# Where the input is split and where the output bias is added in a fused decoder layer

### Which function is being tuned?

```python
def _L0_attn_ref(x, W_Q, b_Q, W_K, b_K, W_V, b_V, W_O, b_O):   # x: 8 x 256 x 256, 16 heads of 128
    Q = jnp.einsum('btc,ncd->btnd', x, W_Q) + b_Q
    K = jnp.einsum('btc,ncd->btnd', x, W_K) + b_K
    V = jnp.einsum('btc,ncd->btnd', x, W_V) + b_V
    Q, K = _apply_rope(Q, cos, sin), _apply_rope(K, cos, sin)
    scores = jnp.einsum('bqnd,bknd->bnqk', Q, K) / math.sqrt(d_head)
    probs = jax.nn.softmax(jnp.where(causal, scores, -jnp.inf), axis=-1)
    z = jnp.einsum('bnqk,bknd->bqnd', probs, V)
    return jnp.einsum('bqnd,ndm->bqm', z, W_O) + b_O
...
x = _layernorm(x + _L0_attn_ref(x, ...), axis=-1)
x = _layernorm(x + _L0_xattn_ref(x, ctx_2048, itok_BxS_0_1023, ...), axis=-1)
x = _layernorm(x + _L0_ffn_ref(x, ...), axis=-1)
```

### What was edited?

- ScalarE and VectorE split only batches 0 and 1 ahead of step -8. Batches 2 and 3 follow in step -6 (ScalarE) and -5 (VectorE), batches 4 to 7 one per step in steps -4 to -1.
- The bias is added to two tiles in step -1, and to two more in each odd step from 1 to 13 of the first pair of heads; each addition of an output projection waits until its tiles have their bias.
- The split of the first output weights moves from step -6 to step -5, on ScalarE and on GpSimd.
- The two series of unread matmuls (13 and 16) are left out.

```diff
-        BO_STEPS = 6
...
 # GpSimd, step
-                if s == -6:
+                if s == -5:
                     split_lo_wo(0, 3)
...
 # ScalarE
-            for b in range(B):
+            def split_x(b):
+
                 act.wait_ge(x_in[b // 2], 16)
                 cols = slice(b * T, (b + 1) * T)
                 act.activation(xh[:, :, cols], xraw[:, :, cols], ACT.Copy).then_inc(xh_ready, 1)
-                if b == 1:
-                    act.wait_ge(bias_in, 32)
+
+            split_x(0)
+            split_x(1)
+            act.wait_ge(bias_in, 32)
             act.wait_ge(cst_in, 80)
             act.activation(identb[:, :], ident[:, :], ACT.Copy).then_inc(consts, 1)
...
                 if s == -6:
+                    split_x(2)
+                    split_x(3)
+                if s == -5:
                     split_w(woh[0][:, :, :], oraw[:, :, :], oraw_in, 16)
+                if -4 <= s < 0:
+                    split_x(s + 8)
...
 # VectorE
-            for b in range(B):
+            def split_lo_x(b):
+
                 dve.wait_ge(xh_ready, b + 1)
                 cols = slice(b * T, (b + 1) * T)
                 dve.tensor_tensor(xl[:, :, cols], xraw[:, :, cols], xh[:, :, cols].bitcast(F32),
                                   ALU.subtract).then_inc(xl_ready, 1)
+
+            split_lo_x(0)
+            split_lo_x(1)
...
                     dve.wait_ge(wo_done, (pair + ahead) * B + (b + 9))
+                    dve.wait_ge(y_init, 2 * b + 2)
                     dve.wait_ge(yadd_done, (pair + ahead) * B + (b + 1))
...
-                if -BO_STEPS <= s < 0:
+                if s == -5:
+                    split_lo_x(2)
+                    split_lo_x(3)
+                if -4 <= s < 0:
+                    split_lo_x(s + 8)
+                if pair == 0 and s >= -1 and s % 2 == 1 and s < UNITS - 1:
                     dve.wait_ge(y_in, 16)
-                    each = -(-NT // BO_STEPS)
-                    for i in range((s + BO_STEPS) * each, min(NT, (s + BO_STEPS + 1) * each)):
+                    for i in (s + 1, s + 2):
                         dve.tensor_tensor(yx[:, i, :], yx[:, i, :], bo[:, :], ALU.add).then_inc(y_init, 1)
-                if s == -1:
-                    dve.wait_ge(y_init, NT)
...
 # TensorE
-            def early_fill(count):
-
-                for _ in range(count):
-                    pe.matmul(bank[7][:, 0:T], wqkh[0][0][:, 0, 0:P], xh[:, 0, 0:T], start=True, stop=True)
...
-                if early and s == -7:
-                    early_fill(13)
-                if early and s == -5:
-                    early_fill(16)
```

### What did one profiled run look like?

How to read it: one execution, slowest core, us unless ns; L and a number is a source line. 1 busy time by engine, 2 the same in 40 slices (tenths; PEclk the granted TensorE clock), 3 DMA queues, 4 the chain that set the end, 5 groups by cost and what they waited for, 6 DMA issues and landing times.

```text
span 1069.3 us, 21013 instructions
## 1 busy us (share of the span) xinstructions
PE 1016.6 (95%) x7146; PEld 927.0 (87%) x7146; DVE 866.1 (81%) x2166; ACT 598.1 (56%) x1590; POOL 369.9 (35%) x307
## 2 busy tenths in 40 slices
PE   4899999999999999999999999999999899899994
PEld 4799999999999999999998768888888688677784
DVE  5999999999999999999999788888888673333267
ACT  4566666666666666666666465455663532333334
POOL 3343333332433333324323433333331366133300
PEclk9999999999999999999999999999999999999997
DMA  9800000000100000000000001000000613233234
GB/s 339 308 27 15 9 24 11 16 23 5 29 12 11 22 11 21 21 2 2 1 2 1 26 1 60 1 1 1 1 2 1 195 65 104 74 106 110 76 115 136
DMA packets 27467, 53.10 MB, mean 50 GB/s; under 512 B 4971, under 2 KB 15851, under 8 KB 26923
## 3 DMA queue, kind: packets, MB, share of 16 engines
q1 hardware_dynamic: 23235, 42.00, 12.2%
q0 software_dynamic: 3408, 9.34, 2.5%
q10 hardware_dynamic: 720, 0.42, 0.1%
HBM read 40.31 MB, written 16.59 MB: 53 GB/s over the span
## 4 chain that ended last, share of the span: by engine, by line
PE 79%; DVE 6%; issue 6%; ACT 5%; POOL 2%; DMA 1%; SPq 0%; ACTq 0%; POOLq 0%; DVEq 0%
PE bank L1463 12%; PE bank L1464 12%; PE bank L1465 12%; PE bank L1668 5%; PE bank L1553 5%; PE bank L1505 4%; PE bank L1837 4%; PE bank L1542 3%; PE bank L1857 3%; PE bank L1645 2%; PE bank L1554 2%; PE bank L1504 2%; PE bank L1640 2%; PE bank L1809 2%; PE bank L1470 2%
## 5 line engine op out<-in xcount | busy, mean ns | idle before, releaser
L659 POOL TENSOR_TENSOR qkr<-rcos,rsin 128x512 f32<-128x512 f32 x128 | 165.1, 1289 | 283.0 <-DVE rsin L1058 197.5
L798 ACT ACTIVATE qkb<-bank,bqk 128x256 f32<-128x256 f32 x256 | 107.3, 470 | 168.7 <-PE bank L1465 168.7
L1463 PE MATMUL bank<-xh,wqkh 128*128 128x256 f32 x512 | 167.9, 328 | 11.7 <-POOL wqkl L631 11.7
L1464 PE MATMUL bank<-xh,wqkl 128*128 128x256 f32 x512 | 143.7, 281 | 0.0
L1465 PE MATMUL bank<-xl,wqkh 128*128 128x256 f32 x512 | 143.7, 281 | 0.0
L1463 PEld LDWEIGHTS bank<-xh,wqkh 128*128 128x128 f32 x512 | 97.0, 189 | 15.1 <-issue 9.8
L1464 PEld LDWEIGHTS bank<-xh,wqkl 128*128 128x128 f32 x512 | 96.9, 189 | 3.2
L1465 PEld LDWEIGHTS bank<-xl,wqkh 128*128 128x128 f32 x512 | 96.7, 189 | 0.0
L1056 DVE TENSOR_TENSOR rcos<-qkb,cosT 128x512 f32<-128x512 f32 x128 | 89.1, 696 | 2.6 <-ACT qkb L798 1.4
L1057 DVE TENSOR_TENSOR rsin<-qkb,sinT 64x512 f32<-64x512 f32 x128 | 87.9, 686 | 1.7
L1058 DVE TENSOR_TENSOR rsin<-qkb,sinT 64x512 f32<-64x512 f32 x128 | 87.6, 685 | 1.8
(11 more groups left out here) (254 smaller groups left out, 3015.8 us busy)
## 6 DMA issues: line engine op xcount, KB each, us to landing
slots_x<-in_blank SPq DMA_DIRECT2D x1, 5031.0 KB, 25.5
xg<-slots_x SPq DMA_DIRECT2D x39, 129.0 KB, 2.1
qkraw<-in_wqk SPq DMA_DIRECT2D x16, 256.0 KB, 2.7
back<-token_o SPq DMA_DIRECT2D x16, 256.0 KB, 2.9
weg<-in_weg SPq DMA_DIRECT2D x1, 2816.0 KB
xraw<-in_xT SPq DMA_DIRECT2D x4, 512.0 KB, 7.7
vraw<-in_wv SPq DMA_DIRECT2D x8, 256.0 KB, 2.7
oraw<-in_wo SPq DMA_DIRECT2D x8, 256.0 KB, 2.7
```

Of the source, the lines that this page charges most:

```text
L659: pool.tensor_tensor(qkr[:, k % 2, :, :], rcos[:, k % 2, :, :], rsin[:, k % 2, :, :], ALU.add).then_inc(rope_done, 1)
L798: ins = act.activation(qkb[:, k % 2, j, :], bQK[k % 2][:, j * T:(j + 1) * T], ACT.Identity, bias=bqk[:, bass.ds(col, 1)])
L1463: pe.matmul(dst, lh, rh, start=first, stop=False)
L1464: pe.matmul(dst, ll, rh, start=False, stop=False)
```

### How fast was the old version?

| | us |
|---|---|
| median of 3 runs | 1074.2 (1073.62 to 1077.19) |
| the profiled execution, its own time | 1071.09 |
| its span in the profile | 1069.3 |
| TensorE (PE) busy | 1016.6 (95%) |
| VectorE (DVE) busy | 866.1 (81%) |
| ScalarE (ACT) busy | 598.1 (56%) |
| GpSimd (POOL) busy | 369.9 (35%) |

### What was expected?

Bounds: a chain of waits up to 17.5 us, VectorE to about 51 us, then TensorE. 1074.2 less 6 (filling) plus 1.5 (additions in the first pair) gave about 1069.7 us, range 1066.5 to 1073.0.

### What happened to the run time?

Change in run time: +0.49%.

The changed kernel takes 1079.96 us (median of 11 runs, 1074.77 to 1083.49) against 1074.2 us (11 runs, 1071.85 to 1077.98): ratio 1.0049, 95% interval 1.0034 to 1.0063. Timed again on another occasion, 12 runs beside 23 of the kernel before, the ratio is 1.0020 (1.0001 to 1.0040). Both intervals lie above 1, so it is slower; whether 0.2 or 0.5% is nearer is left open. A gain of 4.5 us was forecast.

The account below looks back on a forecast made before the run.

Parts of the forecast that it names:

- the sum for VectorE in the filling: Steps -6 to -1: VectorE loses 14 of 16 bias additions, about 5 us, gets six subtractions, 3.7 us: 1.3 us less.
- The head: Start of kernel: second head's weights rounded at 11.8 instead of 15.51 us, first scores earlier by as much, about 3.7 us.
- What the filling could give: Gain forecast by the end of the filling, from earlier head, less VectorE work and no repeated matmuls: about 6 us.
- the repeated matmuls: Step -5: 2.05 us of them stand ahead of the second scores; perhaps 1 us of that is on VectorE's path.
- The first pair: First pair of heads: 14 bias additions just fit on average into VectorE's free time; 1.5 us taken as lost.
- The way to a slower kernel: VectorE limits the whole first pair (5 to 6 us), lower TensorE clock eats head's gain: about 1078 us; chance of slower 0.06.
- The clock: TensorE's granted clock should stay at 1.00, since the gaps that the repeated matmuls covered shrink.

### Why was the prediction wrong?

The forecast was 1069.7 us, 4.5 us faster; the kernel became slower, by 0.49% in one timing and 0.20% in another. The traces are compared by the starts of GpSimd's rotary additions, one for each unit (a batch of one head); units 0 to 7 fill the pipeline.

- **Main cause.** Four of the six subtractions that were moved into the filling steps wait there for ScalarE. In steps -4 to -1, the last four of the filling, ScalarE rounds a batch as the last thing of its step, behind exponentials that wait for VectorE's row maxima of the same step; VectorE subtracts that batch at the end of the same step. The waits are 0.94, 1.29, 1.65 and 1.65 us, 5.5 us together, on the engine that sets the pace of the filling. With the rounding alone moved one step earlier these waits are gone, the filling ends 4.6 us ahead of the kernel before instead of 1.4 us behind it, and the kernel takes 1073.13 us, 0.21% (0.03 to 0.39) less than the kernel before.
- **The step that failed** is the sum for VectorE in the filling: it loses 14 of 16 bias additions, about 5 us, and gets six subtractions, 3.7 us, so 1.3 us less. The durations came out near that (an addition took 0.37 us, a subtraction 0.69, two together 1.28), but the sum took a moved instruction at its duration alone and the wait ahead of it at nothing. Ahead of the loop each subtraction followed directly on its rounding, with nothing else between the roundings; in its new place the input comes from another engine's in-order program, where it stands behind work that depends on VectorE in the same step. The diff showed this: both halves of the split carry the same step.
- **The head was right.** That the second head's weights would be rounded 3.7 us earlier was said; it was 3.6 us (15.51 to 11.87 us), and the rotary addition of the first unit came 3.6 us earlier.
- **What the filling could give was too large even without the waits**: 3.7 us of the head and 2.3 us of the filling were forecast, 6 in all. With the waits taken away the head gives 3.7 and the filling 0.9, 4.6 in all. The 1 us that was counted for the repeated matmuls is not there (next point); where the other 0.4 us are wasn't followed up. A collision of VectorE and GpSimd is seen in both kernels and so is not what is missing: with the rounding moved, GpSimd's subtraction for the output weights (1.51 us, from 25.66) falls on one of VectorE's rotary multiplications, which takes 1.69 us instead of 0.69; in the kernel before, a normalisation at 28.20 us takes 1.37 us instead of 0.34 beside GpSimd's rotary addition, which came late behind the same subtraction. The Trainium skill, "SBUF — State Buffer", section "Who interferes with whom", says that a VectorE instruction with two inputs from SBUF and a GpSimd instruction that reads SBUF exclude each other; the trace agrees for the rotary multiplication, 1.69 against 0.69 us.
- **The repeated matmuls** were taken to cost 1 us. Left out of the kernel before by themselves they changed the time by 0.06% (-0.12 to 0.25; the medians are 1077.61 and 1074.54 us), and the trace was 0.67 us behind, not ahead. A gain isn't there, a small loss isn't excluded; the main cause it is not, since the kernel with the rounding moved lacks these matmuls, too, and is faster than the kernel before.
- **The first pair was right.** 1.5 us were to be given back there by the additions; 1.8 us were, in the changed kernel and with the rounding moved. Without the additions next to nothing (0.04 us from unit 9 to unit 24, against 1.44) was lost. VectorE has 38.33 us of work in 40 there, and TensorE's weight loads for the value products wait 0.16 to 0.19 us, seven times, in the steps behind the additions; the kernel before and the one without the additions have no such wait. That badly placed additions would cost something was said; the 1.5 us was an allowance without a sum, so its size is in part luck.
- **The way to a slower kernel that the forecast named**, about 1078 us, is not the one that came, though the time is near it. VectorE as the limit of the whole first pair was to cost 5 to 6 us there, and a lower clock in the filling was to eat the head's gain; the first pair cost 1.8 us, and in the first trace the head's gain was lost in a filling with the clock at 1.00.
- **The clock** was to stay at 1.00, since the gaps shrink. In one trace of the changed kernel it does, from 12 to 50 us; in another it falls to 0.50 at 36 to 38 us, behind a wait of TensorE of 2.00 us that both traces have, and the filling ends 0.7 us later. Nor do all gaps shrink: in step 0, the first behind the filling, TensorE waits 3.29 us (0.74 before). The late rounding makes up about 1.8 us of that wait, which is 1.54 us with the rounding moved, and the additions 0.7 (2.60 us without them). In one trace the clock stayed at 1.00 behind it, in another execution of the same kernel it fell to 0.54, at a loss of some 2.4 us. What decides this, and whether the chip on which a run was made plays a part, is not shown. The Trainium skill, "TensorE: Matmul & The Clock Gate", section "Part 1: The HAM clock gate", says that the gate's observation runs freely and isn't reset by a kernel's start; these two traces fit that, 1.00 and 0.54 after the same 3.29 us, but don't prove it.
- **Left open**: how often that fall happens, and with it whether the loss is nearer 0.2 or 0.5%. The trace that has no such fall is 3.2 us (0.30%) behind at the end of the attention, and the kernel before, delayed by 3.38 us in the first pair and otherwise unchanged, took 0.25% (0.07 to 0.43) longer. Matmuls that filled the wait brought no gain (0.39%, 0.21 to 0.57, slower than the kernel before). Why the clock is lower in some executions behind 600 us, in the delayed kernel before too (0.87 at 820 to 860 us), wasn't looked into.

### What carries over to other kernels?

When work is moved from ahead of a software pipeline into its steps, price the wait as well as the duration: look up where the producer stands in its own engine's program within the same step, and whether something ahead of it depends on the consumer's engine. A producer placed one step earlier than its consumer cost nothing here and was worth 6.0 us at the end of the filling (from 1.4 us behind to 4.6 ahead). An engine whose busy time falls while the stretch gets longer is a sign of such a wait, and the waits by pair of engines name it in one line.

### What did the runs show of the hardware that had not been expected?

The same wait of TensorE, 3.29 us, left the granted clock at 1.00 in one execution and at 0.54 to 0.61 in another of the same kernel; a wait of 2.00 us left it at 1.00 and at 0.50 in the same two. In other kernels of this case it fell to 0.57 behind 2.60 us, and to 0.50 behind 3.77 us.

The time of one unchanged kernel, the one before, was spread over 1070.93 to 1080.71 us (35 runs), more than the change moved, and it goes with the clock: the mean granted clock of an execution was 0.993 to 0.995 in the twelve runs under 1072.6 us and 0.985 to 0.991 in the fifteen above 1076 us. So a difference of two profiled spans (8.5 us here) says little until it is followed stretch by stretch.
